# Stacking the score operands of a head pair in one range of partitions, splitting the value products in halves and re-placing the projection and tail steps

**Profile.** One profiled execution on the slowest core, in us unless ns is written; L12 is line 12 of the kernel. 1 busy time (PEld: TensorE's weight loads), 2 busy tenths in 40 slices (PEclk: granted clock), 3 DMA queues, 4 the chain that ended last, 5 costly groups with the idle time before them and its releaser, 6 DMA issues.

```text
span 278.2 us, 9218 instructions
## 1 busy us (share of the span) xinstructions
PE 234.5 (84%) x3737; PEld 159.7 (57%) x3737; DVE 209.1 (75%) x400; ACT 185.0 (66%) x391; POOL 159.9 (57%) x235
## 2 busy tenths in 40 slices
PE   5948999699996878997999999978997989868773
PEld 4721456466664545675566666655675666546462
DVE  5967849668976649877887999958999898693430
ACT  3420038677966558778778887766987688798641
POOL 5596405787994673849682888595378649200100
PEclk9985579979999779999999999999999799999999
DMA  6779965899999943899513137992209920000001
GB/s 198 225 221 222 217 104 162 278 291 209 228 274 296 216 116 123 186 215 238 162 40 115 40 117 184 233 220 91 79 24 374 358 83 4 2 2 2 0 2 45
DMA packets 26013, 43.08 MB, mean 155 GB/s; under 512 B 5248, under 2 KB 17712, under 8 KB 25456
## 3 DMA queue, kind: packets, MB, share of 16 engines
q1 hardware_dynamic: 20656, 30.23, 42.2%
q0 software_dynamic: 2624, 9.44, 11.5%
q10 hardware_dynamic: 2688, 2.79, 4.1%
HBM read 32.75 MB, written 9.70 MB: 153 GB/s over the span
## 4 chain that ended last, share of the span: by engine, by line
PE 43%; DVE 33%; issue 9%; ACT 7%; DMA 4%; POOL 1%; SPq 1%; POOLq 0%; ACTq 0%; DVEq 0%
DVE smax L828 23%; PE ps_o L1197 14%; PE ps_c L1144 9%; ACT probs L699 5%; PE ps_a L1094 5%; PE ps_a L1159 5%; PE ps_a L1088 4%; DVE mask_min L897 2%; DVE krest L815 2%; DMA qstack<-q_scratch 2%; DMA cols<-in_bias_cols 1%; DMA k_scratch<-kparts 1%; PE ps_c L1280 1%; DVE t_stats L885 1%; PE ps_o L1094 1%
## 5 line engine op out<-in xcount | busy, mean ns | idle before, releaser
L828 DVE TENSOR_REDUCE smax<-ps_c 128x1 f32<-128x512 f32 x256 | 160.9, 684 | 40.2 <-PE ps_c L1144 39.8
L699 ACT ACTIVATE probs<-ps_a 128x512 f32<-128x512 f32 x256 | 136.3, 600 | 37.4 <-PE ps_a L1159 32.9
L1144 PE MATMUL ps_c<-kstack,qstack 51*128 51x512 bf16 x256 | 89.7, 413 | 16.6 <-DVE smax L828 13.1
L1197 PE MATMUL ps_o<-probs,vt 128*9 128x128 f32 x2048 | 72.4, 282 | 8.1 <-issue 6.0
L1159 PE MATMUL ps_a<-qstack,kstack 51*128 51x128 bf16 x928 | 79.1, 222 | 0.0
L1197 PEld LDWEIGHTS ps_o<-probs,vt 128*9 128x9 f32 x2048 | 50.9, 93 | 18.2 <-issue 8.9
L1144 PEld LDWEIGHTS ps_c<-kstack,qstack 51*128 51x128 bf16 x256 | 23.6, 95 | 59.4 <-DVE smax L828 38.7
L1159 PEld LDWEIGHTS ps_a<-qstack,kstack 51*128 51x128 bf16 x928 | 51.9, 96 | 2.6 <-ACT probs L699 2.6
L479 POOL CAST kparts<-krest 128x512 bf16<-128x512 f32 x12 | 7.4, 620 | 30.7 <-DVE krest L815 30.7
L498 POOL CAST mparts<-negmax 128x4 bf16<-128x4 f32 x16 | 3.3, 208 | 31.4 <-DVE negmax L834 31.4
L486 POOL TENSOR_TENSOR kparts<-krest,kparts 128x512 bf16<-128x512 f32 x16 | 18.5, 1158 | 4.7 <-DVE kparts L820 3.7
(11 more groups left out here) (138 smaller groups left out, 250.1 us busy)
## 6 DMA issues: line engine op xcount, KB each, us to landing
k_scratch<-kparts SPq DMA_DIRECT2D x28, 256.0 KB, 4.3
kstack<-k_scratch SPq DMA_DIRECT2D x27, 256.0 KB, 7.9
stage_w<-in_w_up POOLq DMA_DIRECT2D x9, 512.0 KB, 7.1
stage_w<-in_w_down POOLq DMA_DIRECT2D x9, 512.0 KB, 4.7
ctxT<-in_ctxT SPq DMA_DIRECT2D x16, 256.0 KB, 7.1
kstack<-in_mask SPq DMA_DIRECT2D x4, 1024.0 KB, 10.6
kstack<-k_scratch SPq DMA_DIRECT2D x27, 128.0 KB, 9.7
k_scratch<-kparts ACTq DMA_DIRECT2D x4, 256.0 KB, 2.7
```

The source lines that it names most:

```text
L699: nc.scalar.activation(probs[:, n % 2, e, h, :], ring(("key", n, e, h)), ACT.Exp).then_inc(p_ready[h], 1)
L828: nc.vector.tensor_reduce(smax[:, g % 2, e, h, c:c + 1], ps_c[:, n % 3, :], AX.X, ALU.max).then_inc(a_max, 1)
L1144: nc.tensor.matmul(ps_c[:, n % 3, :], qstack[at, p, S * b:S * b + S], kstack[at, b % 2, p, 512 * c:512 * c + 512], start=True, stop=True). ...
L1197: ins = nc.tensor.matmul(ps_o[32 * j:32 * j + DK + 1, 0:S], vt[:, b % VT, 4 * c + t, 4 * z + j, :], probs[:, n % 2, e, h, 128 * t:128 * t ...
```

**Starting point.**

- runs: 282.36, 284.6, 282.23 us; median 282.36
- the profiled execution: 281.51 us, of which 278.2 us span and 3.31 us around it
- granted TensorE clock, mean: 0.938 of full speed
- busy share of the span: PE 84%, DVE 75%, ACT 66%, POOL 57%
- moved by DMA: 43.08 MB, 155 GB/s on average

**Task.**

```
x = x + xattn(layernorm(x), ctx, ctx)      # 16 heads of width 8, 128 queries x 2048 keys per batch
x = x + attn(layernorm(x))                 # one head of width 128, 128 x 128
x = x + ffn(layernorm(x))                  # 128 -> 512, butterfly, gelu, butterfly, 512 -> 128
xattn: scores = (q Wq + bq)(k Wk + bk)^T / sqrt(8); softmax over keys (mask 0 -> -1e9); times v; times Wo
```

**Change tried.**

- **Stacking.** The first head's rows end at partition 63 (ones and maxima in 0 to 15, pieces in 16 to 63), the second's begin at 64 (eight rows of ones, the "foot", then pieces in 72 to 119). `k_scratch` holds, for each head, all 48 rows of pieces and the 8 rows of ones, in memory order, so that a quad's `get_k` is one transfer of 104 partitions. For that `put_k` writes each of the six slots by itself (128 KB each, six transfers a chunk), and a new `put_ones` writes the foot of each batch (four transfers). All `get_k` are issued by SP, and `put_k` of the first piece in batch 0 stays on ACT. The matmuls contract 64 and 56 rows.
- **Halves.** `outputs(n - 1)` is issued in two halves of 8 products, one after each e of wave n.
- **Places.** A place may hold several tasks; two k projections of batch 3 come in two pieces. v of batch 1 is projected wholly in the lead-in, its four chunks and the maxima spread over half waves. Tail steps and v projections get other places; `split_max` of the next quad goes ahead of the k pieces of waves 2 and 3 on POOL.

```diff
-MAX_ROW, MROWS = 0, 3
-ROW = (3, 11, 19, 27, 35, 43)
-ROWS = 51
+SLOTS, FOOT = 48, 8
+MEM_ROWS = SLOTS + FOOT
+SLOT_ROW = (64 - SLOTS, 64 + FOOT)
+HEAD_ROWS = (slice(0, 64), slice(64, 64 + MEM_ROWS))
...
-        TAIL_AT = dict(zip(((2, 0), (3, 1), (6, 1), (7, 1), (8, 1), (9, 1), (10, 1), (13, 1)), TAIL))
+        TAIL_AT = dict(zip(((2, 1), (3, 0), (6, 1), (7, 1), (8, 1), (10, 1), (11, 1), (15, 0)), TAIL))
+        K_AT = {1: ((0, 0), (1, 0), (2, 0)), 2: ((4, 0), (9, 0), (10, 0), (16, 0)), 3: ((20, 0), (24, 0), (28, 0), (34, 0))}
+        V_AT = {2: ((5, 1), (7, 0), (10, 1), (14, 1)), 3: ((16, 1), (17, 1), (21, 1), (28, 1))}
+        FIRST_AT = {('prep', 3, 'k', 3): (33, 1), ('prep', 3, 'k', 1): (23, 1)}
+        PV = "H0"
-        for wave, b, c in ((0, 1, 1), (1, 1, 2), (2, 1, 3), (4, 2, 0), (8, 2, 1), (12, 2, 2), (16, 2, 3), (20, 3, 0), (24, 3, 1), (28, 3, 2), (32, 3, 3)):
-            PREP_AT[wave, 0] = ("prep", b, "k", c)
-        PREP_AT[0, 1] = ("prep", 1, "v", 3)
-        for c in range(CHUNKS):
-            PREP_AT[4 * c + 2, 1] = ("prep", 2, "v", c)
-            PREP_AT[(18, 20, 21, 27)[c], 1] = ("prep", 3, "v", c)
...
+        def put_ones(eng, b):
+            eng.wait_ge(ones_ready, 1)
+            dst = k_scratch[b].rearrange("(p e) r k -> e p r k", e=2)[0][:, SLOTS:MEM_ROWS, :]
+            eng.dma_start(dst, kstack[0:PAIRS, 0, 0:1, :].broadcast_to([PAIRS, FOOT, KEYS])).then_inc(ones_out, 16)
...
+            for s in range(len(K_PART)):
+                if K_PART[s] == part:
+                    eng.dma_start(k_scratch[b, :, DK * s:DK * s + DK, sl], kparts[:, 2 - part, sl]).then_inc(k_out[c], 16)
...
-            for row, n, r in K_LOADS:
-                for h in heads:
-                    src = k_scratch[b, r:r + n, :, 512 * c0:512 * c1].rearrange("r (z e h) k -> r z e h k", z=QUADS, e=2)
-                    eng.dma_start(kstack[64 * h + row:64 * h + row + n, b % 2, 2 * z:2 * z + 2, 512 * c0:512 * c1],
-                                  src[:, z, :, h, :]).then_inc(done, 16)
+            src = k_scratch[b].rearrange("(p e) r k -> (e r) p k", e=2)[0:MEM_ROWS + SLOTS, 2 * z:2 * z + 2, 512 * c0:512 * c1]
+            eng.dma_start(kstack[SLOT_ROW[0]:SLOT_ROW[1] + SLOTS, b % 2, 2 * z:2 * z + 2, 512 * c0:512 * c1], src).then_inc(done, 16)
...
-                if m == 3:
-                    put(("prep", 1, "v", 0), V_BANK[0])
-                if m == 4:
-                    put(("prep", 1, "v", 1), V_BANK[1])
-                    put_shared(("max", 0, "max", 0))
-                    pe.wait_ge(xnT_ready, 2)
-                    put(("prep", 1, "v", 2), V_BANK[2])
+                    elif (m, e) == (3, 0):
+                        put(("prep", 1, "v", 0), V1_BANK[0])
+                    elif (m, e) == (3, 1):
+                        pe.wait_ge(v_ready, 2)
+                        put(("prep", 1, "v", 1), V1_BANK[1])
+                    elif (m, e) == (4, 0):
+                        put_shared(("max", 0, "max", 0))
...
-                if n >= 1:
-                    outputs(n - 1)
+                    for task, piece, pieces in pieces_at(n, e):
+                        put_shared(task, ring(task), piece, pieces)
+                    if PV == "H0" and n >= 1:
+                        outputs(n - 1, 2 * e, 2 * e + 2)
```

More of the change, by code:

```diff
@@ L209, in shared_task, with tasks_at @@
+        PV = "H0"
+        OUT_AT = (1, 0)
+        PREP_AT = {}
+        for what, table in (("k", K_AT), ("v", V_AT)):
+            for b, places in table.items():
+                for c, at in enumerate(places, CHUNKS - len(places)):
+                    PREP_AT.setdefault(at, []).append(("prep", b, what, c))
+        LAST_PIECE = {task: at for at, tasks in PREP_AT.items() for task in tasks}
+        def tasks_at(n, place):
             b, at = divmod(n, CHUNKS * QUADS)
             g, c = divmod(n, CHUNKS)
-            if (c, place) == (1, 0) and g >= 1:
-                return "out", g - 1, "out", 0
+            found = []
+            if (c, place) == OUT_AT and g >= 1:
+                found.append(("out", g - 1, "out", 0))
@@ L390, in _ @@
             for c in range(1, CHUNKS - 1):
-                for slot in (2, 0):
-                    put_k(sp, 1, c, slot)
+                for part in range(3):
+                    put_k(sp, 1, c, part)
             put_q(sp, 1, 0, 3)
@@ L397, in _ @@
             sp.dma_start(up_y[:, 0, :], w_exp).then_inc(in_ffn, 16)
-            for slot in (2, 0):
-                put_k(sp, 1, CHUNKS - 1, slot)
+            for part in range(3):
+                put_k(sp, 1, CHUNKS - 1, part)
             get_q(sp, 1, (0, 1), 0, PAIRS, q_in[1])
@@ L407, in _ @@
                 sp.dma_start(dst[:], src).then_inc(in_tail, 16)
-            for slot in (2, 0):
-                put_k(sp, 2, 0, slot)
+            for b in range(2, B):
+                put_ones(sp, b)
+            for part in range(3):
+                put_k(sp, 2, 0, part)
             sp.dma_start(down_y[:, STAGES % 2, :], w_conT).then_inc(in_ffn, 16)
@@ L415, in _ @@
                 load_ctx(3, c)
-            for slot in (2, 0):
-                put_k(sp, 2, 1, slot)
+            for part in range(3):
+                put_k(sp, 2, 1, part)
             get_k(sp, 1, 3, 0, CHUNKS, k_in[1][3])
@@ L420, in _ @@
                 load_ctx(3, c)
-            for slot in (2, 0):
-                put_k(sp, 2, 2, slot)
+            for part in range(3):
+                put_k(sp, 2, 2, part)
             sp.wait_ge(row_out, 16)
@@ L425, in _ @@
                          allow_slow_non_contiguous=True).then_inc(in_row, 16)
-            for slot in (2, 0):
-                put_k(sp, 2, CHUNKS - 1, slot)
+            for part in range(3):
+                put_k(sp, 2, CHUNKS - 1, part)
             for b in range(2, B):
@@ L434, in _ @@
                     for c in range(CHUNKS):
-                        for slot in (2, 0):
-                            put_k(sp, b + 1, c, slot)
+                        for part in range(3):
+                            put_k(sp, b + 1, c, part)
             for h in range(2):
@@ L598, in _, with split_rests @@
             split_max(0)
-            for c in range(CHUNKS - 1):
+            for c in range(CHUNKS - len(K_AT[1])):
                 split_second(1, c)
                 split_third(1, c)
-            K_AT = {wave // CHUNKS: task for (wave, place), task in PREP_AT.items() if task[2] == "k"}
+            def split_rests(g, waves):
+                for n in waves:
+                    for place in range(2):
+                        for _, b, what, c in PREP_AT.get((CHUNKS * g + n, place), []):
+                            if what == "k":
+                                split_second(b, c)
+                                split_third(b, c)
             for g in range(G):
@@ L975, in _ @@
                     wave_max(n + LEAD, 0)
[L976 to L981 removed]
+                for task in tasks_at(n - 1, 1) if n else []:
+                    if task[2] == "k":
+                        take(task, ring(task))
+                for task in before_e1:
+                    if task[0] == "out":
+                        take_sums(task[1])
+                        if task[1] % QUADS == QUADS - 1:
+                            normalise(task[1] // QUADS)
+                    elif task[0] == "tail":
+                        take(task, ring(task))
                 if ahead:
@@ L1091, in put @@
                     pe.wait_ge(in_wv, 16)
-                    for t in range(4):
+                    for t in range(4 // pieces * piece, 4 // pieces * (piece + 1)):
                         key = 512 * c + 128 * t
```

251 lines of the change are left out of this document (137 added, 114 removed).

**Forecast.** Neither engine alone was taken as the bound: DVE and PE take turns, DVE waiting 32.1 us for `by_query`. Terms -4.0 - 4.0 + 2.2 - 2.7 + 0.5 + 1.5 = -6.5 gave 275.0, 275.9 on the median; 8-in-10 range 266 to 287.

**Effect.** Change in run time: -2.8%.

The changed kernel took 275.31 us (273.38, 275.32, 276.31, 275.29), the kernel before beside it 282.63 (282.23 to 284.6): ratio 0.972, 95% interval 0.965 to 0.979. Forecast were 275.9, and faster. The total came out as summed; several of its terms didn't. The ratios in this text leave disturbed runs out, so they can differ by up to 2% from the quotient of the medians.

What follows compares the result with a forecast made beforehand.

Steps and rivals of the forecast that it cites:

- v projections: Outputs behind v projections, in halves: DVE's gap shrinks, 0.5 us for each of 8 chunks, -4.0 us.
- Tail steps: Whole outputs no longer right behind tail steps: half of about 8 us of DVE gaps saved, -4.0 us.
- k projections: Half the outputs now follows each k projection: 0.2 us lost for each of 11 chunks, +2.2 us.
- Maxima of quad 1: `split_max` on POOL moves ahead of the third k chunk, so PE and DVE wait less: -2.7 us.
- The start: More transfer issues on SP, ACT's `get_q` later; wait for q still ends last: +0.5 us, between -0.5 and +3.
- The lead-in: v of batch 1 needs its keys half a wave earlier, behind more transfers: +1.5 us, between 0.3 and 6.8.
- Set to nothing: Costed at 0: more matmul rows, the memset of ones, and unchanged work in the last six waves and tail.
- No gain: Rival, 19%: halves of outputs wait for ACT's exponentials at 26 places, 6.2 us, giving 282.1 on the median.
- Deeper: Rival, 17%: DVE becomes the bound as waits for `by_query` go; floor 257 us, halfway to the sum 266.
- Slower: Rival, 16%: added transfers double PE's stalls inside outputs and delay batch 1's keys past about 31 us; 287.7 us.

Runs made afterwards that it cites:

- One reordering: Changed kernel with ACT's start reordered: k roundings and v copies no longer behind all twelve key writes; 275.7 us, ratio 0.976.
- The two reorderings: Changed kernel with ACT's start reordered (275.7 us), then also batch 1's first two context chunks ahead of key chunks 2 and 3 on SP (275.0 us).

**Why the prediction was right, step by step.**

**Waves.** The steps there sum to -8.5; the table shows -7.5 in DVE's waits, and the waves shortened by 8.7. v projections: -4.0 forecast, -4.4 in the table. Tail steps: -4.0 and -5.4. k projections: +2.2 and +2.5, gaps of 0.77 where I gave 0.4 to 0.6. Maxima of quad 1: -2.7 and -3.1, but 2.6 come back at 194 us, on a load that POOL waits for, which I didn't look for. The four terms came out about in size, but I credited v and the tail to the halves, which holds only in part. The tail is mostly theirs: places alone leave it at 6.6, halves on top bring it to 1.4. v is shared: places alone bring it to 4.2, halves alone to 3.6, both to 2.7. Places alone also win 3.1 at the maxima and 1.1 at k, and so bring the waits to 24.9 by themselves; halves at the old places win little, since k rises to 6.5. In kernels without stacking, places on their own are worth 11 to 12 us and halves on top of them 2.5 to 7, by the ratios 0.961 for places and 0.952 and 0.935 for both.

One row of the working was misread. The gap of 0.97 in the first line of the earlier trace rows follows a v projection, so nine gaps follow tail steps, 7.0 us in all (table), and the largest of them, 2.71 us, holds 1.65 in which PE waited for exponentials. Half of 7.0 would have been 3.5 instead of 4.0.

**Transfers in the waves** stood at nothing in the sum. The two stalls of the earlier trace rows and those like them went, DVE's 9.0 us behind them with them, and so did most of the rest of 3.4; in their place came 11.5 us of DVE's waits behind late keys and late context. The two nearly cancel, 12.4 before and 12.7 after. That the waits came out near 22 is in this part luck.

**The start** is the step that failed in size: +0.5 forecast, +5.1 to +6.4 at the first score. I said that the wait for q remains what ends last and that most issues leave while SP would wait. It did end last, but q left ACT behind 9.9 us of issues, at 19.54. An issue there took 0.62 us and the first three 1.45 each, not 0.46. One reordering brought the first scores 3.8 us forward, so the issues are most of it, but the total didn't follow.

**The lead-in.** Context of batch 1: +1.5 forecast, landing at about 30.6; it landed at 35.9, 6.8 us behind the 29.1 of before: at my upper bound, and it overlaps with the late start. Taken together, +2.0 was forecast and +5.0 measured at wave 0. The two reorderings show that neither wait alone is the cause: with one gone, the next transfer is late. 1.8 MB more passed before wave 0 than without stacking (10.02 and 8.23); at 219 GB/s that is 8 us of transfer, and wave 0 came 5.1 us later in the pair shown.

**Set to nothing:** the last six waves and the tail won 2.9 us. Behind the last `by_key`, halves are worth 0.9 to 1.6 us in each of the three pairs of kernels (40.0 to 39.0, 38.3 to 37.4, 38.7 to 37.1), and places alone 1.7 (40.0 to 38.3). The 2.9 and the 1.5 outside the span, for which no view shows a cause, cover what the start cost beyond its term. That the total was met to 0.6 us is thus partly luck.

**The rivals.** *No gain* falls: PE waited for exponentials ahead of outputs for 1.5 us in four places, not 26. *Deeper* falls in the changed kernel, and comes close without stacking: 267.4 against 266, with 261.0 and 263.0 the two shortest executions. *Slower*: its condition came true, the context of batch 1 landed after 31 us; I said that this decides, and it didn't, since the waves won more than the context lost. Its other half did not come as told: PE's idle inside outputs, with no releaser, fell from 6.0 us to 0.8. The transfers' price in the waves came instead as the two waits for keys and context, 8.0 us of PE's time, so the mechanism of this rival was at work, and the gain would have been larger without it.

The stalls of the earlier trace rows look like such places of the program too; for the kernel before only the distances say so. In seven stretches between two standstills of the same profile (before and the kernels without stacking or with halves alone) PE ran 246, 247, 251, 251, 493, 983 and 1962 recorded instructions, which is 1, 1, 1, 1, 2, 4 and 8 times 245 to 251. The Trainium skill, "Runtime: NRT & Kernel Launch", section "Instruction fetch mechanics", gives blocks of 256 instructions and calls the cost of crossing from one to the next mostly hidden. The traces come close to that distance. They agree on the cost for most crossings: some 30 such stretches fit into the program, and a profile shows no more than three to five standstills over 0.5 us. Those that show cost 0.6 to 2.8 us each. That fetching causes them is not shown, only the distances and, in one kernel, that they move with the program.

**What to carry to other kernels.**

Where a wait is a meeting of two tasks on one engine, try moving one before splitting the other, and cost each alone. A layout that saves reads later is paid for ahead of the first result, where transfers have no cover: count the bytes that must pass before the first wave, since reordering them only changes which one is late. Ahead of idle time that names no releaser, look up first when the data of the next instruction landed; only where nothing came late may it belong to a place in the program, and a few filling instructions more or less then show whether it moves.

**What the runs showed that I had not expected.**

The two longest idle stretches of PE, which the profile gives to no releaser, were waits for transfers, and SP took 13.0 us to issue six writes where two had taken 0.9. The lead-in ran at a granted clock of 0.50 to 0.74 in 20 to 46 us from kernel to kernel; the same v projection of eight matmuls takes 2.08 us there at half clock and 1.16 at full. And the key writes at the start cost ACT 1.45 us each when three were issued at 6.8 us, and 0.62 later.
